# Slots of the work beneath blocks are dealt anew: gathers and scatters one to a slot, over 128 slots

## The chip, the cores and the metric

The kernel runs on one core of a Trainium2 chip. The metric is the device time of one execution in microseconds, and lower is better. The kernel before took 1851.53 us (median of 3 runs, 1841.31 to 1858.38).

## The reference

The program computes two transformer-like layers over x of 8 x 256 tokens with 256 features, all in float32. Each of four steps is followed by a residual and a layer norm:

1. causal attention with 16 heads of 128,
2. a mixture of experts (L0): 32 experts of width 96, the best 6 of them for each token by a sigmoid gate, plus a shared expert of width 192,
3. a state-space step (SSM): an input projection, a causal convolution of 4 taps, a scan with a decay for each of 8 heads, a gate, an RMS norm and an output projection,
4. a mixture of experts (L1): 16 experts of width 176, the best 4 within 2 of 4 groups, plus a shared expert of width 352.

```
x = _layernorm(x + _L0_attn_ref(x, ...))
x = _layernorm(x + _L0_ffn_ref(x, ...))
x = _layernorm(x + _L1_attn_ref(x, ...))
x = _layernorm(x + _L1_ffn_ref(x, ...))
```

## The kernel before

The 2048 tokens are 16 tiles of 128 rows, dealt into two **halves** of 8 tiles and four **quads** (also called pairs, p = 0 to 3) of 4 tiles. Each step of a routed expert layer has three parts. A **scatter** (L650) on GpSimd, an indirect DMA, writes the 128 rows of a tile to the places of one of their choices in a DRAM buffer `xs`, sorted by expert: 6 for each tile in L0, 4 in L1. Then **blocks** of 128 sorted rows are worked on: SyncE loads the expert's weights (640 or 320 KB) and the rows, TensorE turns the rows (L1633) and does gate and up (L426), ScalarE does the silu (L826 for L0, L822 and L823 for L1), VectorE the product `b_act` (L1159 for L0, L1154 and L1155 for L1), TensorE the down projection, ScalarE copies the result (L839), and SyncE stores it to DRAM (`os`). Last, a **gather** (L666) on GpSimd, again an indirect DMA, fetches a tile's results from `os` into `og`, and VectorE's `combine` (L1139, L1142) adds them to x with their weights.

All blocks of both layers form one list, `STREAM`, of 316: blocks 0 to 31 are L0's shared expert, 32 to 110 the routed blocks of L0's first half, 111 to 189 those of its second, 190 to 205 the first half of L1's shared expert, 206 to 252 and 253 to 299 L1's routed blocks by halves, 300 to 315 the rest of L1's shared expert. Each engine's program is a loop over this list, written out in full: at each n it issues its part of the blocks n, n + 1 and n + 2.

The gathers and combines of L0, the layer norm, the whole SSM step, the gating of L1 and L1's scatters lie **beneath** blocks: they are dealt to numbered **slots**. After its part of block n each engine does its part of the slots that `slots_at(n)` gives, in program order. The slots of half h = 0 lie beneath blocks 111 to 189, those of h = 1 beneath blocks 190 to 244. Pair p = 2h + i starts at slot `FRONT[i]`; o = v - FRONT[i] counts from there: layer norm and turn before o = 0, input projection and convolution at o = 1 to 7 (L1256), the eight heads' scans on VectorE at o = 11 to 25 (L1278), their `mixes` on GpSimd two slots later (L681), their products on TensorE two after that (L1604), output and layer norm at o = 33 to 43, gating at 43 to 47, then scatters and the table of L1. Within a slot the engines are tied by semaphores alone; nothing ties an engine to the slot number itself.

On GpSimd the order is: at slot 0 `all_stored`, a wait until all results of the half before are in DRAM; then gathers, mixes, square adds and scatters as the slots give them. A gather waits only for its buffer: `og` holds two tiles (MIX_RING = 2), so the gathers of tile j + 2 wait until tile j is combined. A scatter waits only before the first of a quad, for `placed`.

Of the kernel before, what the change touches and what calls it, by code (L numbers as in the profile page):

```python
# [47 lines left out]
HALVES = 2  # L48
HALF_TILES = TILES // HALVES
# [5 lines left out]
L0 = dict(layer=0, experts=32, width=96, top=6, up=2 * 96)  # L55
L1 = dict(layer=1, experts=16, width=176, top=4, groups=4, top_groups=2, up=3 * P)
# [42 lines left out]
FIRST = {}  # L99
# [53 lines left out]

FRONT = 18, 50
SLOTS = 102
SPAN = (FIRST[0, 1], FIRST["shared", 0]), (FIRST["shared", 0], FIRST[1, 1] - 8)


def slots_at(n):

    for h, (a, b) in enumerate(SPAN):
        if a <= n < b:
            for v in range((n - a) * SLOTS // (b - a), (n - a + 1) * SLOTS // (b - a)):
                yield h, v

GATHERED = 0, 3, 6, 9, 18, 21, 27, 31  # L170
COMBINED = (4, 5), (7, 8), (10, 11), (13, 14), (25, 26), (28, 29), (32, 34), (37, 38)


TAIL = FIRST[1, 1]


def tail_mix(j):

    return TAIL + 8 + 5 * j if j < HALF_TILES else FIRST["shared", 1] + (5, 8, 10, 12)[j - HALF_TILES]


def load_at(n):
# [25 lines left out]
def program(nc, x_rows, x_cols, attn_w, l0_gate, l1_gate, l0_w, l1_w, l0_shared, l1_shared, in_w_rows, ssm_cols, out_w, out):  # L208
    with ExitStack() as ctx:
# [259 lines left out]
        def _(sp):  # L469
# [102 lines left out]
            for n in range(BLOCKS + 1):  # L572
# [8 lines left out]
                for h, v in slots_at(n):  # L581
                    for i in range(2):
                        p, o = 2 * h + i, v - FRONT[i]
                        if o == 5:
# [14 lines left out]
        def _(pool):  # L599
# [60 lines left out]
            def gather(f, t, ks):  # L660

                i = f["layer"] * TILES + t
                if ks[0] == 0:
                    wait(pool, combined, i - MIX_RING + 1)
                for k in ks:
                    pool.indirect_dma_start(og[:, i % MIX_RING, k, :], None, os[f["layer"]][t // HALF_TILES],  # L666
                                            bass.IndirectOffsetOnAxis(ap=back_of[f["layer"]][:, t, k:k + 1], axis=0)).then_inc(og_loaded[i % MIX_RING], 16)
# [23 lines left out]
            for n in range(FIRST[0, 1], BLOCKS):  # L691
                for h, v in slots_at(n):
                    if v == 0:
                        all_stored(L0, h)
                    for j in range(HALF_TILES):
                        if 0 <= v - GATHERED[j] < 3:
                            k = 2 * (v - GATHERED[j])
                            gather(L0, HALF_TILES * h + j, (k, k + 1))
                    for i in range(2):
                        p, o = 2 * h + i, v - FRONT[i]  # L700
                        for hd in range(NH):
                            if o == 13 + 2 * hd:
                                mixes(p, hd)
                        for j in range(1, EJ):
                            if o == 20 + 4 * j:
                                square_add(p, j)
                        if i == 0 and 48 <= o < 64:
                            scatter(L1, p, o - 48)
                        if i and o == 48:
                            scatter(L1, p)  # L710
                if n == tail_mix(0) - 3:
                    all_stored(L1, 0)
                for j in range(HALF_TILES):
                    if n == tail_mix(j) - 3:
                        gather(L1, j, range(L1["top"]))
# [5 lines left out]
        def _(act):  # L721
# [167 lines left out]
            for n in range(BLOCKS):  # L889
# [9 lines left out]
                if n == 10:  # L899
                    scores()  # L900
                for h, v in slots_at(n):
                    for i in range(2):
                        p, o = 2 * h + i, v - FRONT[i]
                        for c in range(DC):
# [933 lines left out]
```

## Time and profile before

| what | value |
|---|---|
| median of 3 runs | 1851.53 us |
| the profiled execution, its own time | 1850.39 us |
| its span in the trace | 1848.6 us |
| TensorE busy | 1493.5 us (81%) |
| VectorE busy | 995.6 us (54%) |
| ScalarE busy | 751.7 us (41%) |
| GpSimd busy | 448.7 us (24%) |
| mean DMA rate | 179 GB/s |

The profiled execution lies 1.1 us below the median, and 1.8 us of its time lie outside the span. In the trace attention ends near 660 us, L0's shared blocks near 786, the routed blocks of its first half near 936, those of the second near 1241, block 252 near 1611, block 299 near 1768, and the rest is the tail. A stretch of the trace is named by its two times in microseconds from the start of the span.

### The profile page before, as it was taken

What the parts mean: (1) busy time and instruction counts of PE and PEld (TensorE: products, weight loads), DVE (VectorE), ACT (ScalarE), POOL (GpSimd) and SP (SyncE); (2) the same over time, 40 slices, a digit from 0 to 9 for tenths busy, and PEclk for the clock granted to TensorE, in tenths of its full rate; (3) what the DMA queues carried; (4) which work ended last, traced back from release to release, by engine and by line L of the source; (5) the groups of instructions that cost most, each with busy time, mean ns of one, the idle gap of its engine ahead of it and who ended that gap; (6) DMA issues with size and microseconds to landing.
All of it is one profiled execution on the core that took longest, in us unless ns stands there. A gap on an engine that the chain in (4) does not pass through costs nothing.

```text
span 1848.6 us, 30360 instructions
## 1 busy us (share of the span) xinstructions
PE 1493.5 (81%) x9344; PEld 1240.5 (67%) x9344; DVE 995.6 (54%) x3299; ACT 751.7 (41%) x2326; POOL 448.7 (24%) x422
## 2 busy tenths in 40 slices
PE   7999999999997342688856888984689998798992
PEld 6988988988986342577745666773456667566661
DVE  5777777777777320161114757542486764154345
ACT  5555655655653100244423436430243633233420
POOL 1000000001000747100033420815342080222133
PEclk9999999999998655799987999995799999899996
DMA  8472461551600214089976755853155586799922
GB/s 301 159 263 68 193 254 39 229 219 50 253 1 1 94 56 156 29 276 313 315 250 185 237 167 162 266 156 122 53 180 180 166 260 193 240 297 309 321 90 74
DMA packets 173078, 331.71 MB, mean 179 GB/s; under 512 B 17280, under 2 KB 85888, under 8 KB 171680
## 3 DMA queue, kind: packets, MB, share of 16 engines
q1 hardware_dynamic: 157600, 288.31, 47.2%
q0 software_dynamic: 15360, 41.96, 6.8%
q8 instruction: 58, 0.95, 0.2%
q14 instruction: 60, 0.49, 0.1%
HBM read 196.41 MB, written 133.27 MB: 178 GB/s over the span
## 4 chain that ended last, share of the span: by engine, by line
PE 49%; DVE 17%; another core or an unknown queue 10%; issue 9%; ACT 7%; DMA 5%; POOL 2%; SPq 1%; DVEq 0%; ACTq 0%; POOLq 0%
PE psum L426 40%; DMA l_os<-b_out 4%; PE psum L1633 2%; DVE x L1142 2%; PE psum L1455 2%; ACT p_sb L766 1%; DVE s_sb L1171 1%; PE psum L1604 1%; PE psum L1466 1%; DVE conv L1256 1%; DVE stats L976 1%; DVE x L990 1%; ACT p_sb L764 1%; ACT kT_hi L742 1%
## 5 line engine op out<-in xcount | busy, mean ns | idle before, releaser
L426 PE MATMUL psum<-xbT,bw 128*96 128x128 f32 (+1 forms) x2392 | 325.7, 285 | 13.0 <-issue 6.8
L426 PEld LDWEIGHTS psum<-xbT,bw 128*96 128x96 f32 (+1 forms) x2392 | 298.5, 186 | 18.9 <-issue 11.2
L666 POOL DMA_INDIRECT og<-l_os,l_back_of x160 | 160.4, 1003 | 510.0 <-DMA l_os<-b_out 282.8
L426 PE MATMUL psum<-bw,b_act 96*128 96x256 f32 (+2 forms) x692 | 222.6, 413 | 72.3 <-ACT b_out L839 27.1
L1159 DVE TENSOR_TENSOR b_act<-psum,b_gated 96x128 f32<-96x128 f32 x190 | 53.9, 285 | 334.9 <-ACT b_gated L826 265.4
L650 POOL DMA_INDIRECT xs<-x,row_of x160 | 165.6, 1035 | 221.0 <-DVE row_of L1062 176.3
L426 PEld LDWEIGHTS psum<-bw,b_act 96*128 96x128 f32 (+2 forms) x692 | 107.8, 196 | 115.5 <-issue 74.8
L426 PE MATMUL psum<-l_shared_w,b_act 128*128 128x256 f32 (+1 forms) x192 | 71.4, 470 | 135.2 <-issue 71.6
L1154 DVE TENSOR_TENSOR b_act<-psum,b_gated 128x128 f32<-128x128 f32 x126 | 36.6, 290 | 254.4 <-ACT b_gated L823 198.2
L614 POOL TENSOR_TENSOR aw_lo<-aw_raw,aw_hi 128x512 fp32r<-128x512 f32 x32 | 41.2, 1291 | 484.7 <-ACT aw_hi L732 484.7
L839 ACT ACTIVATE b_out<-psum 128x256 f32<-128x256 f32 x252 | 96.7, 384 | 139.4 <-PE psum L426 83.8
L815 ACT ACTIVATE xbT<-psum 128x256 f32<-128x256 f32 x252 | 95.9, 380 | 122.0 <-PE psum L1633 110.2
L764 ACT ACTIVATE p_sb<-s_sb,neg_max 128x128 f32<-128x128 f32 x128 | 51.6, 403 | 210.6 <-DVE neg_max L1171 210.6
L426 PEld LDWEIGHTS psum<-l_shared_w,b_act 128*128 128x128 f32 (+1 forms) x192 | 34.0, 221 | 152.1 <-issue 119.7
L826 ACT ACTIVATE b_gated<-psum 96x128 f32<-96x128 f32 x190 | 52.0, 273 | 191.5 <-remote 88.0
L822 ACT ACTIVATE b_gated<-psum 128x128 f32<-128x128 f32 x126 | 35.0, 278 | 223.1 <-PE psum L426 144.3
L426 PE MATMUL psum<-xT_hi,aw_hi 128*128 128x512 f32 x256 | 103.7, 405 | 10.3 <-POOL aw_lo L614 10.0
L1633 PE MATMUL psum<-ident,xb 128*128 128x128 f32 x504 | 106.1, 293 | 5.6 <-ACT xbT L815 4.7
L1633 PEld LDWEIGHTS psum<-ident,xb 128*128 128x128 f32 x504 | 66.1, 148 | 54.0 <-issue 42.1
L1142 DVE SCALAR_TENSOR_TENSOR x<-og,l_mix_of,x 128x256 f32<-128x256 f32 x160 | 87.5, 547 | 27.4 <-DMA og<-l_os,l_back_of 22.2
L426 PE MATMUL psum<-xT_hi,aw_lo 128*128 128x512 f32 x256 | 101.9, 398 | 0.0
L426 PEld LDWEIGHTS psum<-xT,l_shared_w 128*128 128x128 f32 (+1 forms) x640 | 92.7, 212 | 13.4 <-issue 10.8
(217 smaller groups left out, 3726.4 us busy)
## 6 DMA issues: line engine op xcount, KB each, us to landing
xs<-zeros SPq DMA_DIRECT2D x42, 1792.0 KB, 17.4
bw<-l_w SPq DMA_DIRECT2D x94, 640.0 KB
bw<-l_w SPq DMA_DIRECT2D x158, 320.0 KB
xb<-xs SPq DMA_DIRECT2D x252, 128.0 KB
l_os<-b_out SPq DMA_DIRECT2D x124, 256.0 KB
decay_all<-decay_dram SPq DMA_DIRECT2D x32, 384.0 KB
aw_raw<-attn_w SPq DMA_DIRECT2D x8, 1024.0 KB, 6.9
xs<-x,row_of POOLq DMA_INDIRECT x160
```

The lines of the kernel that those rows point to most:

```text
L426: last = nc.tensor.matmul(out_ap, w, m, start=start and n == 0, stop=stop and n == len(pairs) - 1, **kw)
L614: pool.tensor_tensor(aw_lo[:, w], aw_raw[:, w], aw_hi[:, w].bitcast(F32), ALU.subtract).then_inc(aw_split, 1)
L650: pool.indirect_dma_start(xs[q // 2], bass.IndirectOffsetOnAxis(ap=row_of[:, t, k:k + 1], axis=0), x[:, t, :], None) \
L666: pool.indirect_dma_start(og[:, i % MIX_RING, k, :], None, os[f["layer"]][t // HALF_TILES], bass.IndirectOffsetOnAxis(ap=back_of[f["layer" ...
L764: act.activation(p_sb[:, u % 3, 0:P], s_sb[:, u % 2, 0:P], ACT.Exp, bias=neg_max[:, u % 3, 0:1], scale=-1.0, accum_out=row_sum[:, u % 3, 0:1])
L815: act.activation(xbT[:, r % 2].rearrange("p c t -> p (c t)"), psum[:, TURN_BANK, 0:DC * BLOCK], ACT.Copy).then_inc(xbT_ready, 1)
L826: act.activation(b_gated[h, n % 2, 0, :], psum[h, gu_bank(n), 0:P], ACT.Silu).then_inc(b_gated_ready, 1)
L839: act.activation(to, psum[:, DOWN_BANK, 0:D], ACT.Copy).then_inc(b_copied, 1)
L1142: ins = dve.scalar_tensor_tensor(x[:, t, :], og[:, i % MIX_RING, k, :], mix_of[f["layer"]][:, t, k:k + 1], x[:, t, :], ALU.mult, ALU.add)
L1159: dve.tensor_tensor(b_act[h, n % 2, 0, :], psum[h, gu_bank(n), P:2 * P], b_gated[h, n % 2, 0, :], ALU.mult).then_inc(bt_ready, 1)
L1455: last = pe.transpose(psum[:, PT_BANK, i * P:(i + 1) * P], p_sb[:, u % 3, i * P:(i + 1) * P], ident[:])
L1633: last = pe.transpose(psum[:, TURN_BANK, c * BLOCK:(c + 1) * BLOCK], xb[:, r % XB_RING, c * P:(c + 1) * P], ident[:])
```

## The change

The number of slots of a half goes from 102 to 128, and they are no longer spread evenly. `MARKS` gives, for each half, (slot, block) points between which slots are dealt evenly: in half 0, slots 0 to 26 lie beneath the 28 blocks 111 to 138, slots 27 to 109 beneath the 33 blocks 139 to 171, slots 110 to 127 beneath the 18 blocks 172 to 189. In half 1, slots 0 to 26 lie beneath the 24 blocks 190 to 213, slots 27 to 109 beneath the 21 blocks 214 to 234, slots 110 to 127 beneath the 14 blocks 235 to 248. The pairs start 12 slots later (30 and 62 for 18 and 50). A tile's six gathers take six slots of their own, one after another from slot 6j on, and its combine comes in the two slots 6j + 7 and 6j + 8. The scatters of the first pair of a half come at every second slot from o = 48 to 58 and at each from 60 to 69, those of the second pair at each slot from o = 48 to 63, where all 16 stood in the one slot o = 48. In the tail, the combines of tiles 8 to 11 go from the blocks 305, 308, 310 and 312 to 306, 309, 312 and 315. No instruction is added or removed.

```diff
-FRONT = 18, 50
-SLOTS = 102
-SPAN = (FIRST[0, 1], FIRST["shared", 0]), (FIRST["shared", 0], FIRST[1, 1] - 8)
+FRONT = 30, 62
+MARKS = (((0, FIRST[0, 1]), (27, FIRST[0, 1] + 28), (110, FIRST["shared", 0] - 18), (128, FIRST["shared", 0])),
+         ((0, FIRST["shared", 0]), (27, FIRST["shared", 0] + 24), (110, FIRST[1, 1] - 18), (128, FIRST[1, 1] - 4)))
+SLOTS_AT = {}
+for _h in range(HALVES):
+    for (_v, _n), (_w, _m) in zip(MARKS[_h], MARKS[_h][1:]):
+        for _s in range(_v, _w):
+            SLOTS_AT.setdefault(_n + (_s - _v) * (_m - _n) // (_w - _v), []).append((_h, _s))
 def slots_at(n):
-    for h, (a, b) in enumerate(SPAN):
-        if a <= n < b:
-            for v in range((n - a) * SLOTS // (b - a), (n - a + 1) * SLOTS // (b - a)):
-                yield h, v
-GATHERED = 0, 3, 6, 9, 18, 21, 27, 31
-COMBINED = (4, 5), (7, 8), (10, 11), (13, 14), (25, 26), (28, 29), (32, 34), (37, 38)
+    return SLOTS_AT.get(n, ())
+GATHERED = tuple(6 * j for j in range(HALF_TILES))
+COMBINED = tuple((6 * j + 7, 6 * j + 8) for j in range(HALF_TILES))
+SCATTERED = tuple(range(48, 60, 2)) + tuple(range(60, 70)), tuple(range(48, 64))
...
-    return TAIL + 8 + 5 * j if j < HALF_TILES else FIRST["shared", 1] + (5, 8, 10, 12)[j - HALF_TILES]
+    return TAIL + 8 + 5 * j if j < HALF_TILES else FIRST["shared", 1] + (6, 9, 12, 15)[j - HALF_TILES]
...
-                        if 0 <= v - GATHERED[j] < 3:
-                            k = 2 * (v - GATHERED[j])
-                            gather(L0, HALF_TILES * h + j, (k, k + 1))
+                        k = v - GATHERED[j]
+                        if 0 <= k < L0["top"]:
+                            gather(L0, HALF_TILES * h + j, (k,))
...
-                        if i == 0 and 48 <= o < 64:
-                            scatter(L1, p, o - 48)
-                        if i and o == 48:
-                            scatter(L1, p)
+                        if o in SCATTERED[i]:
+                            scatter(L1, p, SCATTERED[i].index(o))
```

## Rows read from the trace of the kernel before

**Rows 1.** Stretches: length, busy PE, PEld, DVE, ACT, POOL, PE clock, DMA share, GB/s
```profile
786.00:936.00 150.00, 129.58 (x962) 115.57 (x961) 44.42 (x165) 71.42 (x240) 0.00 (x0) 1.00 0.93 304
936.00:1002.00 66.00, 36.72 (x189) 31.20 (x188) 22.14 (x67) 15.11 (x47) 35.16 (x36) 0.72 0.69 213
1002.00:1100.00 98.00, 81.48 (x444) 58.77 (x443) 69.05 (x119) 46.76 (x109) 33.55 (x23) 0.95 0.67 201
1100.00:1199.00 99.00, 88.56 (x513) 67.61 (x511) 60.95 (x152) 49.25 (x111) 40.91 (x27) 0.97 0.66 204
1199.00:1241.00 42.00, 35.33 (x226) 31.44 (x225) 19.09 (x106) 15.86 (x42) 2.91 (x3) 0.92 0.49 153
1241.00:1319.00 78.00, 38.06 (x161) 26.88 (x161) 24.05 (x74) 7.67 (x28) 44.99 (x47) 0.67 0.37 119
1319.00:1444.00 125.00, 109.32 (x555) 77.19 (x556) 84.90 (x162) 53.59 (x115) 34.84 (x26) 0.95 0.46 143
1444.00:1526.00 82.00, 76.36 (x434) 54.77 (x432) 58.24 (x134) 37.99 (x91) 40.50 (x27) 0.98 0.77 235
1526.00:1611.00 85.00, 65.65 (x375) 52.08 (x374) 26.61 (x130) 25.20 (x71) 15.42 (x16) 0.88 0.67 211
1611.00:1768.00 157.00, 140.87 (x844) 103.17 (x842) 73.67 (x277) 60.34 (x188) 30.39 (x32) 0.97 0.89 294
1768.00:1849.00 81.00, 45.07 (x248) 32.11 (x248) 39.03 (x122) 11.67 (x39) 31.05 (x32) 0.76 0.24 73
```

**Rows 2.** Timeline of POOL alone: start, duration, line, idle before and its releaser
```profile
942.77 1.00 POOL L666 DMA_INDIRECT og<-l_os,l_back_of  x1 [195.81 <-DMA l_os<-b_out]
...
964.25 0.96 POOL L666 DMA_INDIRECT og<-l_os,l_back_of  x1 [0.30 <-issue]
...
1237.32 0.99 POOL L650 DMA_INDIRECT xs<-x,row_of  x1 [39.28 <-DVE row_of L1062]
...
1257.63 0.98 POOL L666 DMA_INDIRECT og<-l_os,l_back_of  x1 [0.30 <-issue]
...
1271.46 0.95 POOL L666 DMA_INDIRECT og<-l_os,l_back_of  x1 [0.30 <-issue]
...
1567.14 0.99 POOL L650 DMA_INDIRECT xs<-x,row_of  x1 [41.30 <-DVE row_of L1062]
```

**Rows 3.** Timeline of ACT alone: the silu of a block after four long waits
```profile
968.20 0.27 ACT L826 ACTIVATE b_gated<-psum 96x128 f32<-96x128 f32 x1 [7.35 <-remote]
...
1271.88 0.28 ACT L822 ACTIVATE b_gated<-psum 128x128 f32<-128x128 f32 x1 [21.88 <-remote]
...
1308.26 0.28 ACT L822 ACTIVATE b_gated<-psum 128x128 f32<-128x128 f32 x1 [12.17 <-remote]
...
1588.37 0.28 ACT L822 ACTIVATE b_gated<-psum 128x128 f32<-128x128 f32 x1 [9.50 <-remote]
```

**Rows 4.** Two longer stretches, columns as in Rows 1: 83 slots lie in each
```profile
980.70:1232.50 251.80, 210.33 (x1180) 162.14 (x1180) 152.66 (x374) 111.63 (x264) 86.02 (x62) 0.93 0.65 197
1308.90:1558.60 249.70, 221.64 (x1179) 160.27 (x1180) 164.12 (x378) 101.91 (x236) 78.94 (x56) 0.94 0.57 174
```

**Rows 5.** Line L1159 alone, one instruction for each L0 block: length, DVE busy
```profile
786.00:936.00 150.00, 22.71 (x81) 1.00 0.93 304
...
980.00:1232.40 252.40, 18.06 (x64) 0.93 0.65 197
```

**Rows 6.** Line L1154 alone, one instruction for each L1 block: length, DVE busy
```profile
1308.00:1558.00 250.00, 12.66 (x44) 0.94 0.56 174
...
1611.00:1768.00 157.00, 13.50 (x47) 0.97 0.89 294
```

**Rows 7.** Chain that ended last, in order of time: ten shared L1 blocks
```profile
1784.21 27.51 PE psum L426 x160
```

**Rows 8.** Instructions that write tile `og`: duration in ns, least, median, longest
```profile
L666 POOL DMA_INDIRECT og<-l_os,l_back_of x160: 943/949/2467, 942.8 to 1834.5; - x160
```

**Rows 9.** POOL's mixes, groups of instructions, 936 to 1611: busy, mean ns, idle
```profile
L681 POOL TENSOR_TENSOR mix<-mix,gram 128x768 f32<-128x768 f32 x32 | 60.0, 1879 | 141.3 <-DVE mix L1278 140.9
```

## The prediction

> **What bounds the kernel now.** I read the busy times by stretch first. In the two halves that the change touches, 936 to 1241 and 1241 to 1611, TensorE is the busiest engine: 83 to 93% of the stretches 1002 to 1199 and 1319 to 1526, at a granted clock of 0.95 or more. But there are three poor stretches: 936 to 1002, 1241 to 1319 and 1526 to 1611, where it is busy 37 of 66, 38 of 78 and 66 of 85 us at 0.72, 0.67 and 0.88 of its clock [rows 1]. Busy time multiplied by granted clock is TensorE's work at full clock: 26 + 77 + 86 + 33 = 222 us in the 305 of half 0, and 26 + 104 + 75 + 58 = 262 us in the 370 of half 1 [rows 1]. So 83 and 108 us are idle or half speed, more than half of it in those three stretches.
>
> The timelines show what stands there. GpSimd issues indirect DMAs back to back at 1.25 to 1.27 us each: 18 gathers from 942.8 to 965, 16 scatters from 1237.3 and then at once 12 gathers to 1272.4, 16 scatters from 1567.1 [rows 2]. In each such run ScalarE's silu of the next block comes late by 7.4, 21.9 and 9.5 us, and by 12.2 us at 1308 in a later run of gathers, released by nothing that the trace shows, each time within about 3 us of the end of the run or inside its last issue [rows 2, 3]. I don't know why other engines' hand-offs stop in such a run; I take the row as it is: a run of 12 to 18 costs about 10 us, one of 28 about 30.
>
> **The change part by part.** All instructions stay: 96 gathers and 64 scatters of the two halves and their DMAs, and what SyncE issues. Only the order moves, so I price stretches.
>
> A block is worth this: an L0 block among blocks alone takes 150 / 81 = 1.85 us, of which TensorE is busy 129.58 / 81 = 1.60, with the DMA engines 93% busy [rows 1, 5]. A routed L1 block takes 157 / 47 = 3.34 with a combine beside every fifth, TensorE 3.0 [rows 1, 6]; I use 3.1 where no combine lies. A shared L1 block takes 2.75 (27.51 us for 160 records, 16 for each) [rows 7].
>
> Half 0, **slots 0 to 26**, 28 blocks. The first 12 gathers still follow each other at once, since GpSimd is held by the ring and not by slots. Tile 0 is combined beneath block 119, about when these 12 are issued, so tile 2's gathers join on and make 18, as now. Hence as now until 968.5, 32.5 us with 8 blocks done; after it a tile has 6.2 blocks, 11.5 us, for its 6 x 1.25 = 7.5 us of gathers, and no combine waits. 20 blocks at 1.85 are 37: together 69.5 us.
>
> **Slots 27 to 109**, 33 blocks. The same 83 slots (now 15 to 97) took 980.7 to 1232.5, 251.8 us with 64 blocks [rows 4, 5]. Taking out 31 blocks at TensorE's 1.60 leaves 202. The gather stands at 983 to 1002 go, about 8 us (estimate, from the 0.72 clock stretch). Against that, a slot now has 0.4 of a block as cover where it had 0.77. I add 3 us, and come to 197. VectorE would be busy 152.66 - 31 x 0.28 = 144 of them.
>
> **Slots 110 to 127**, 18 blocks at 1.85 = 33. The second pair's 16 scatters have a slot each, but GpSimd has nothing between them and waits only once for `placed`: they remain one run of 16, some 20 us, now beneath L0 blocks. I take 11 us for it, the mean of the 9.5 and 12.2 of [rows 3]. 44 us. Half 0: 69.5 + 197 + 44 = 310.5 against 305, **5.5 us more**.
>
> Half 1, slots 0 to 26, 24 blocks: 16 x 2.75 + 8 x 3.0 = 68. The gathers no longer stand behind 16 scatters, so they start some 8 us after block 189 as at 942.8 and not at 1257.6; tile 8 is combined beneath block 197, when its six have landed. One stand for the run of 12: 10. Together 78, for 24 blocks; now 78 us hold some ten.
>
> Slots 27 to 109, 21 blocks. Now 249.7 us with 44 blocks [rows 4, 6]. Out go 8 shared at 2.75 and 15 routed at 3.0, 67 us: 183. Minus 4 for stands before 1330, plus 6 for lost cover (a slot has 0.25 of a block where it had 0.53): 185, with VectorE busy 164.12 - 23 x 0.58 = 151 of them, 82%. This is the tightest place. Blocks 235 to 252: 18 x 3.1 = 56, plus 12 for the run of 16 scatters, as now: 68. Half 1: 78 + 185 + 68 = 331 against 370, **39 us less**.
>
> SyncE's decay loads now come up to two to an iteration, ahead of the weights of block n + 3 or later, and wait for scans. I cost that at nothing: in the dense part an iteration takes some 9 us in half 1, and the weights lead by three. Without that lead it would be a scan or two a block, 4 us.
>
> The tail: the combines of tiles 8 to 11 come one to three blocks later. The last (2.4 us) then falls behind the last block's product, while gathers that make its hand-offs late may spread out. I take 0, bounds -5 and +5; the 81 us hold only 45 of TensorE [rows 1].
>
> The sum is 5.5 - 39 = -33.5 on 1850.4: 1817, and 1818 on the scale of the median, which lies 1.1 above.
>
> The unknown is the dense part. From below: TensorE at the 83% (work over time) of 1319 to 1444. Its work there is 222 - 46 x 1.6 = 148 and 262 - 68 - 54 = 140 us, so 179 and 169 us instead of 197 and 185: 34 less, 1784. From above: the slots keep the pace of now, 3.03 and 3.0 us each: 252 and 250, which is 120 more. The sum lies nearer the lower end because in the stretches that this work comes from TensorE had little idle time left to give.
>
> A row on GpSimd: a gather takes 0.95 us in the median and up to 2.47 [rows 8]. The Trainium skill, SBUF — State Buffer, section "SBUF: two separate sides", says why this might be: descriptors of such a DMA are written over a port that some VectorE operations lock, and it gives about 3.1 us for a DMA of about 0.6. By that rule alone, packing VectorE's work denser stretches the indirect DMAs beside it. The trace agrees in direction, at 2.47.
>
> **The rivals.**
>
> *Lower end* (0.14): the dense parts run at TensorE's best share and runs of 16 scatters cost little under L0 blocks: 1784 - 11 = 1773. For it: 1444 to 1526 has TensorE 93% busy with VectorE 71%. Against: fewer blocks lie between the dependent steps.
>
> *The slots' own chain becomes the bound* (0.15), the side of slower. In 42 of the 83 slots of a half (for both pairs o = 1 to 6 and 33 to 47) each step needs the one before on another engine: projection, ScalarE, three taps on VectorE, next projection; norm, turn, logits, choice. Now 0.8 and 0.5 of a block cover each. If these slots take 3.3 us and not 2.4 (VectorE's 1.75 a slot and TensorE's work one after the other), it is 42 x 0.9 = 38 us a half, 76 together: 1894. It decides from 2.6 us a slot on, where the gain is used up (33.5 / 84 = 0.4 on those slots, 2.8 there). For it: VectorE at 82% in half 1. Against: at 1444 to 1526, 29 slots and 16 blocks took 82 us, 1.2 us a slot once blocks are taken off.
>
> *Half the gain is given back* (0.16): the sparse ends run at DMA pace and with longer stands. 46 L0 blocks now take the DMA's 1.85 and not TensorE's 1.60, which is counted, but gathers add 128 KB each; if these blocks took 2.2, it is 16 us more, 1834.
>
> *GpSimd is stretched* (0.05): in the dense part 24 gathers and 16 scatters of a half take 2.4 us each, 58 us more on GpSimd. It is busy 74 of 197 us at 1002 to 1199 [rows 1], so most is covered; what shows is tiles 4 to 7, whose six would take 6 x 2.7 = 16 of some 14 us of slots, and the scatters between mixes of 1.88 [rows 9]: some 12 us a half, 1842. This is the case that the rule of the Trainium skill, SBUF — State Buffer, describes.
>
> *The scatters aren't spread* is part of my forecast. If the 16 spread out after all, two stands go, 23 us: 1795, inside my range.
>
> **How the numbers follow.** The forecast (0.50) gives 1818, its own range 1790 to 1836. About 1%, 18.5 us, is what a measurement of this kernel can tell from no change. Faster by more than 1% (below 1833): 0.14, 0.46 of the forecast, and 0.07 of the third rival: 0.67. Within 1%: the rest of the forecast, 0.09 of the third, 0.05 of the fourth, and 0.02 of the chain's mild form: 0.20. Slower: 0.13. The range takes in the lower end and reaches to 1856, where a good part of the chain's case is left out: 1776 to 1856.
>
> **What would show it.** After the change: blocks 111 to 138 take about 70 us, 139 to 171 about 197, 190 to 213 about 78, 214 to 234 about 185; the gathers of half 1 start about 8 us after block 189; two runs of 16 scatters remain, one within blocks 172 to 189, and late silus in them. The granted clock of the start of half 1 rises from 0.67 to above 0.85. I am wrong if blocks 139 to 171 and 214 to 234 take 220 us or more, with VectorE or "issue" ahead of TensorE's waits, or if the runs of indirect DMAs cost nothing now or elsewhere.

## The result, and the profile after

The kernel after takes **1891.1 us** (median, 1886.4 to 1904.9), the kernel before 1855.0 (1841.3 to 1872.0) beside it: ratio **1.022**, interval 1.018 to 1.026. It is slower by 36 us; I had forecast 1818 and a range that ended at 1856. Its profiled execution took 1886.4 us, its span is 1884.5 against 1848.6.

Cut at the blocks that the prediction used as marks (111, 139, 172, 190, 214, 235, 253, 300), the kernel after reads as follows. Columns as in [rows 1].

```profile
931.90:1005.40 73.50, 50.21 (x344) 43.74 (x343) 20.61 (x56) 25.39 (x87) 28.47 (x30) 0.93 0.88 281
1005.40:1222.60 217.20, 163.81 (x804) 121.72 (x802) 146.93 (x354) 86.12 (x173) 79.65 (x56) 0.88 0.48 147
1222.60:1273.00 50.40, 35.82 (x227) 32.09 (x228) 8.22 (x36) 16.11 (x53) 15.38 (x16) 0.78 0.62 198
1273.00:1350.60 77.60, 68.79 (x403) 50.76 (x401) 25.96 (x74) 22.58 (x74) 28.44 (x30) 0.93 0.52 171
1350.60:1571.40 220.80, 171.74 (x790) 120.66 (x788) 147.67 (x349) 75.70 (x153) 75.55 (x56) 0.87 0.45 140
1571.40:1646.40 75.00, 60.45 (x333) 44.90 (x333) 15.75 (x73) 26.07 (x75) 15.39 (x16) 0.83 0.76 246
1646.40:1805.00 158.60, 139.37 (x841) 101.59 (x840) 74.09 (x279) 60.11 (x186) 30.36 (x32) 0.98 0.87 291
1805.00:1884.50 79.50, 44.94 (x248) 32.24 (x248) 38.77 (x120) 11.55 (x39) 30.78 (x32) 0.76 0.25 75
```

Each stretch against its forecast: 73.5 (69.5), **217.2 (197)**, 50.4 (44), 77.6 (78), **220.8 (185)**, 75.0 (68). The six errors are 4.0, 20.2, 6.4, -0.4, 35.8 and 7.0, together 73, as much as lies between 1818 and 1891. Half 0 takes 341.1 us (305.4 before), half 1 373.4 (370.4). The rest is even: 4 us less ahead of block 111, 1.3 more behind block 253.

The forecast of the ends was fair; the middle failed, where the same 83 slots now have half the blocks beneath them. TensorE is busy 164 of 217 and 172 of 221 us there, and its granted clock, the share of full speed that the trace shows, fell from 0.93 and 0.94 [rows 4] to 0.88 and 0.87.

To compare the same slots in every kernel, I take from here on the stretch from the first pair's step sizes to the second pair's row numbers (78 slots; from L1237 to L1065 in the kernel after), and call it the **dense stretch**. Before, with 60 blocks beneath it in half 0 and 42 in half 1:

```profile
1005.50:1236.90 231.40, 198.09 (x1135) 152.18 (x1134) 146.25 (x365) 109.25 (x253) 74.46 (x50) 0.95 0.64 195
1328.60:1566.70 238.10, 211.95 (x1160) 153.95 (x1160) 159.83 (x388) 103.21 (x235) 73.14 (x50) 0.97 0.60 186
```

And after, with 31 and 19:

```profile
1019.10:1224.80 205.70, 158.14 (x782) 117.76 (x781) 140.11 (x330) 83.57 (x166) 73.97 (x50) 0.88 0.47 140
1372.20:1576.70 204.50, 160.89 (x749) 114.78 (x750) 140.92 (x338) 73.79 (x147) 69.86 (x50) 0.87 0.44 137
```

29 blocks fewer took 40 us of TensorE's busy time away but only 25.7 us of time, 0.89 us a block; 23 fewer took 51 us away and gave 33.6, 1.46 a block. I had credited 1.60 and 2.9 (67 us for 23 blocks).

The timeline of GpSimd alone answers to [rows 2]:

```profile
938.91 0.99 POOL L671 DMA_INDIRECT og<-l_os,l_back_of  x1 [193.40 <-DMA l_os<-b_out]
...
952.73 0.95 POOL L671 DMA_INDIRECT og<-l_os,l_back_of  x1 [0.31 <-issue]
964.30 0.95 POOL L671 DMA_INDIRECT og<-l_os,l_back_of  x1 [10.62 <-DVE x L1145]
...
1225.27 0.96 POOL L655 DMA_INDIRECT xs<-x,row_of  x1 [26.91 <-DVE row_of L1065]
...
1244.25 0.96 POOL L655 DMA_INDIRECT xs<-x,row_of  x1 [0.30 <-issue]
...
1275.86 0.98 POOL L671 DMA_INDIRECT og<-l_os,l_back_of  x1 [30.64 <-issue]
```

A slot of its own does not spread a DMA where GpSimd has nothing else to do. The first 12 gathers of a half stand 1.25 us apart, in half 0 the next come in sixes whenever a tile was combined, and the second pair's 16 scatters are one row from 1225.3 to 1245.2. The timeline of ScalarE alone shows the late silus, as in [rows 3]:

```profile
952.48 0.27 ACT L829 ACTIVATE b_gated<-psum 96x128 f32<-96x128 f32 x1 [6.02 <-remote]
...
1235.18 0.27 ACT L829 ACTIVATE b_gated<-psum 96x128 f32<-96x128 f32 x1 [5.30 <-remote]
...
1247.86 0.27 ACT L829 ACTIVATE b_gated<-psum 96x128 f32<-96x128 f32 x1 [8.76 <-remote]
...
1284.38 0.28 ACT L825 ACTIVATE b_gated<-psum 128x128 f32<-128x128 f32 x1 [4.42 <-remote]
...
1599.75 0.28 ACT L825 ACTIVATE b_gated<-psum 128x128 f32<-128x128 f32 x1 [7.40 <-remote]
```

The long one of 21.9 us is gone with the row of 28, as forecast; stands of 4 to 9 us remain.

### The profile page after: what moved, and what is told of

Same layout as the page of the kernel before. It is cut to its first block, busy times and chain, and to the rows that moved or that the text cites. A ratio compares the mean times of both kernels' runs of the same rounds, so it can differ in the third digit from the quotient of the medians.

```text
span 1884.5 us, 30365 instructions
## 1 busy us (share of the span) xinstructions
PE 1508.9 (80%) x9344; PEld 1251.1 (66%) x9344; DVE 995.6 (53%) x3299; ACT 751.6 (40%) x2326; POOL 442.9 (23%) x422
## 4 chain that ended last, share of the span: by engine, by line
PE 48%; DVE 16%; issue 10%; another core or an unknown queue 8%; ACT 7%; DMA 5%; POOL 4%; SPq 1%; DVEq 0%; ACTq 0%; POOLq 0%
PE psum L431 40%; DMA l_os<-b_out 4%; PE psum L1636 2%; PE psum L1458 2%; ACT p_sb L769 1%; POOL mix L686 1%; POOL xs L655 1%; DVE x L1145 1%; DVE stats L979 1%; PE psum L1469 1%; DVE s_sb L1174 1%; DVE x L993 1%; DVE conv L1259 1%; POOL og L671 1%
## 5 line engine op out<-in xcount | busy, mean ns | idle before, releaser
L431 PE MATMUL psum<-xbT,bw 128*96 128x128 f32 (+1 forms) x2392 | 330.1, 287 | 14.4 <-issue 7.4
L671 POOL DMA_INDIRECT og<-l_os,l_back_of x160 | 156.3, 977 | 587.8 <-DMA l_os<-b_out 307.2
L655 POOL DMA_INDIRECT xs<-x,row_of x160 | 161.6, 1010 | 193.5 <-DVE row_of L1065 148.9
L842 ACT ACTIVATE b_out<-psum 128x256 f32<-128x256 f32 x252 | 96.6, 383 | 145.7 <-PE psum L431 77.6
L431 PE MATMUL psum<-l_shared_w,b_act 128*128 128x256 f32 (+1 forms) x192 | 65.1, 435 | 95.5 <-DVE b_act L1162 61.9
L431 PE MATMUL psum<-xT_hi,aw_lo 128*128 128x512 f32 x256 | 102.1, 399 | 0.0
L431 PE MATMUL psum<-xT_lo,aw_hi 128*128 128x512 f32 x256 | 101.6, 397 | 0.0
L431 PE MATMUL psum<-xT,l_shared_w 128*128 128x128 f32 (+1 forms) x640 | 96.4, 305 | 0.0
```

Source lines behind the costliest of these rows:

```text
L431: last = nc.tensor.matmul(out_ap, w, m, start=start and n == 0, stop=stop and n == len(pairs) - 1, **kw)
L655: pool.indirect_dma_start(xs[q // 2], bass.IndirectOffsetOnAxis(ap=row_of[:, t, k:k + 1], axis=0), x[:, t, :], None) \
L842: act.activation(to, psum[:, DOWN_BANK, 0:D], ACT.Copy).then_inc(b_copied, 1)
```

## The experiments

All ratios are to the kernel before, on the same chip, with a 95% interval. The experiments ran on three chips, on which the kernel before took 1852 to 1861 us, and the kernel after was not timed again beside them: a distance to its 1891 is good to some 10 us. Where an experiment leaves out a part of the computation, this is named with it, and only its time is read. A dense stretch comes from one trace; those of two kernels with the same marks (after and `one_slot`, before and `tail_alone`) differ by up to 3 us. "Dense stretch a / b" means half 0 / half 1.

### Where the slots lie, and whether GpSimd may run ahead

**`even`**: the 128 slots spread evenly, which undoes the packing.

```
-MARKS = (((0, ..), (27, FIRST[0, 1] + 28), (110, FIRST["shared", 0] - 18), (128, ..)), ...
+MARKS = (((0, FIRST[0, 1]), (128, FIRST["shared", 0])), ((0, FIRST["shared", 0]), (128, FIRST[1, 1] - 4)))
```

> The changed kernel, but with its 128 slots dealt evenly over the blocks of each half (one stretch of marks instead of three). Theory A (the slots' own chain is the bound where they are dense, so that a block beneath them costs only 0.9 us in half 0 and 1.5 us in half 1): slots 27 to 109 get 18 more blocks in each half, 17 and 26 us more, and the ends lose 18 x 1.85 = 33 and 18 x 2.8 = 50 us, less about 12 us for gathers that come closer: some 30 us faster than the changed kernel, about 1861 us, ratio 1.005. Rival B (the loss comes from the new places of gathers, scatters and tail combines, not from the density): stays at 1.02.

Measured: 1883.8 us, 1.011 (1.006 to 1.016); dense stretch 223.4 / 239.0 with 48 / 36 blocks. In between, and 23 us short of theory A: the packing accounts for a third to a half of the loss (23 us over its own kernel before are left of 36; by the ratios 1.1% of 2.2%), the rest was there without it.

**`paced`**: the kernel after, but GpSimd issues a gather or a second-layer scatter of a slot only when block n - 2 has its output product.

```
                         if 0 <= k < L0["top"]:
+                            pool.wait_ge(b_down_done, n - 1)
                             gather(L0, HALF_TILES * h + j, (k,))
...
                         if o in SCATTERED[i]:
+                            pool.wait_ge(b_down_done, n - 1)
                             scatter(L1, p, SCATTERED[i].index(o))
```

> The changed kernel with one wait more before each L0 gather and each L1 scatter on GpSimd: it waits until the block before the last one is through its down projection (a constant count of b_down_done), so that they really go out about one to a slot. Theory C (a run of indirect DMAs back to back stops the hand-offs of the other engines): the late silus of 7 to 22 us go, blocks 172 to 189 take 35 us instead of 50, blocks 111 to 138 some 8 us less, half 1 some 20 us less: 30 to 45 us faster than the changed kernel, about 1855 us, ratio 1.00. Rival D (each indirect DMA costs its share wherever it stands, or the late silus have another cause): within 8 us of the changed kernel, ratio 1.02.

Measured: 1856.0 us, **0.996** (0.992 to 0.999), 35 us less than the kernel after, or 40 to 50 if each is taken against the kernel before on its own chip. The stretches of blocks 111 to 138, 172 to 189 and 190 to 213:

```profile
933.70:998.60 64.90, 51.12 (x346) 45.42 (x345) 20.66 (x57) 26.00 (x86) 27.96 (x29) 0.92 0.96 313
1217.60:1254.80 37.20, 31.55 (x227) 28.72 (x228) 8.33 (x37) 15.68 (x53) 15.39 (x16) 0.95 0.79 268
1254.80:1323.50 68.70, 65.98 (x402) 48.74 (x401) 25.99 (x74) 22.82 (x74) 28.41 (x29) 0.98 0.56 183
```

They fell from 73.5, 50.4 and 77.6 us, with blocks 235 to 252 (67.7 for 75.0) by 38 us in all, while both packed stretches grew a little (219.0 and 223.6 for 217.2 and 220.8). The 16 scatters now take 28 us and not 20, two or so to a block from the fifth on, as the timeline of GpSimd shows:

```profile
1220.25 0.96 POOL L655 DMA_INDIRECT xs<-x,row_of  x1 [27.54 <-DVE row_of L1067]
...
1233.60 0.96 POOL L655 DMA_INDIRECT xs<-x,row_of  x1 [1.71 <-PE psum L431]
1235.13 0.96 POOL L655 DMA_INDIRECT xs<-x,row_of  x1 [0.57 <-issue]
...
1247.30 0.96 POOL L655 DMA_INDIRECT xs<-x,row_of  x1 [0.57 <-issue]
```

The longest wait of a silu released by nothing that the trace shows is 2.2 us in these stretches. So the stands come with the rows of indirect DMAs, and holding GpSimd to the blocks ends them; slots alone don't. Rows of four to seven at 1.25 us still stand there in `paced`, with no longer wait than that.

**`even_paced`**: both edits.

> Both edits: 128 slots dealt evenly, gathers and scatters tied to the blocks. A and C: both gains add, 1891 - 30 - 35 = 1826 us, ratio 0.985. A alone: 1.005. C alone: 1.00. Neither: 1.02.

Measured: 1854.6 us, 0.996 (0.993 to 0.999). The two don't add: pacing gives 29 us here too, but once the rows are broken up, packing and even spreading cost the same. The expectation missed by 28 us.

**`one_slot`**: the second pair's 16 scatters back in one slot, `(48,) * 16` for `tuple(range(48, 64))`.

> The kernel after, with the 16 scatters of the second pair of each half put back into one slot (48) as in the kernel before. GpSimd has no work between them, and in the kernel after they ran 1.27 us apart in one row all the same, so the theory says no change: within 3 us of the kernel after, ratio 1.018 to 1.024, blocks 172 to 190 at 50 us, 235 to 253 at 75 us. Rival (the spread over 16 slots costs or gains by itself, since the row starts or ends elsewhere): 5 us or more either way in these two stretches.

Measured: 1895.3 us, 1.022 (1.017 to 1.026); blocks 172 to 189 take 50.5 us and 235 to 252 74.7, as in the kernel after. This part of the change does nothing that can be measured.

**`tail_alone`**: the kernel before with the change's `tail_mix`, `(6, 9, 12, 15)` for `(5, 8, 10, 12)`.

> The kernel before with the change's tail alone (combines of tiles 8 to 11 beneath blocks 306, 309, 312 and 315). My prediction took 0, bounds -5 and +5 us: ratio 0.997 to 1.003. If the last combine falls wholly behind the last block: +2.4 us. If the hand-offs of the last blocks are freed: -5 us.

Measured: 1862.2 us, 0.9995 (0.997 to 1.002). The tail costs nothing, as forecast.

### What holds the dense stretch

**`after_lesspe`** takes away work of TensorE beneath the packed slots: one of the two chunks of each gate and up product is left out.

```
-for c in range(DC)
+for c in range(1 if 139 <= n < 172 or 214 <= n < 235 else DC)
```

> The changed kernel, but the gate and up products of the blocks beneath the dense slots (139 to 171, 214 to 234) take only the first of their two chunks of 128 features, so this part of the computation is left out: TensorE has 33 x 0.47 + 21 x 0.7 = 30 us less to do there. Theory A (the slots' own chain is the bound): under 10 us faster than the changed kernel, about 1885. Rival E (TensorE is the bound there, as my sum had it): 25 to 30 us faster, about 1863.

Measured: 1891.7 us, 1.018 (1.013 to 1.024), dense stretch 206.7 / 207.2:

```profile
1022.50:1229.20 206.70, 151.32 (x662) 108.12 (x661) 139.52 (x330) 83.12 (x166) 74.13 (x50) 0.85 0.46 140
1373.70:1580.90 207.20, 161.91 (x644) 111.52 (x645) 141.70 (x338) 74.01 (x147) 68.51 (x50) 0.81 0.43 135
```

Nothing is gained. But the cut did not take 30 us of TensorE's time away: it is busy 7 us less in half 0 and 1 us more in half 1, because its granted clock fell from 0.88 and 0.87 to 0.85 and 0.81. So the run shows that less work for TensorE in the blocks buys no time here. It doesn't show what less time of TensorE would buy: the products of the slots themselves got slower.

**`before_lesspe`** does the same to the kernel before, over its blocks.

> The kernel before, with the gate and up products of its blocks 123 to 186 and 198 to 242 cut to the first of their two 128-row chunks (part of the computation is left out; the output projections stay). That takes about 0.47 us of TensorE from each 64-row-wide block of half 0 and 0.7 us from each of half 1, some 60 us in all; in the kernel after the same cut over its 54 dense blocks gained nothing. Theory T (in the kernel before TensorE sets the pace only in the stretches where it was busy over 96% of the time: about 16 of the blocks of half 0 and 13 of half 1 lie there): 15 us less, 1838, ratio 0.992. Rival U (TensorE set the pace of all of before's dense slots, as my prediction assumed when it priced a block at 1.60 and 3.0 us): 40 to 60 us less, about 1800, ratio 0.972. Rival W (TensorE's time is not what a block costs even there; the hand-offs between engines are): within 4 us of the kernel before.

Measured: 1839.7 us, 0.993 (0.990 to 0.997), dense stretch 230.5 / 226.2:

```profile
1003.90:1234.40 230.50, 190.81 (x900) 140.73 (x899) 147.72 (x364) 109.37 (x254) 74.80 (x50) 0.85 0.63 195
1325.90:1552.10 226.20, 193.55 (x917) 130.65 (x917) 157.37 (x388) 102.75 (x235) 73.20 (x50) 0.92 0.61 195
```

That is 13 us, which theory T had at 15; but they came nearly all from half 1 (11.9, against 0.9 in half 0), where T had split them about evenly. The cut took some 53 us off TensorE's work at full clock (busy time multiplied by granted clock, an estimate from these rows), but only 7 and 18 us off its busy time, since the clock fell from 0.95 and 0.97 to 0.85 and 0.92. In half 1, 18 us less of TensorE gave 12; in half 0, 7 us less gave 1. So TensorE's work sets the pace in a part of half 1 at most, and the clock takes back about half of what is cut.

**`after_taps1`** and **`before_taps1`** cut VectorE's taps, the multiply-adds of the convolution, from three to one; two are left out.

```
-for e in range(1, TAPS):
+for e in range(TAPS - 1, TAPS):
```

> The changed kernel with one of the three multiply-adds of each convolution job on VectorE (L1259) in place of three; two taps are left out of the computation. VectorE has 20 x 2 x 0.75 = 30 us less, all in slots o = 2 to 6. Theory A: these slots are a chain of projection, ScalarE, VectorE, next projection, so it gets 20 to 30 us faster than the changed kernel, about 1866. Rival E: TensorE is the bound, under 8 us, about 1885.

> The kernel before with the same two taps left out, 30 us less for VectorE. Theory A: TensorE, with twice as many blocks beneath these slots, is the bound, so it gains less than the changed kernel does: 5 to 15 us, ratio about 0.995. If it gains as much as the changed kernel (25 us, ratio 0.987), the chain is as much the bound before as after.

Measured: 1889.6 us, 1.018 (1.012 to 1.024), dense stretch 206.3 / 203.6, and 1845.3 us, 0.996 (0.992 to 0.999), dense stretch 230.8 / 238.9. My theory A wanted 20 to 30 us in the kernel after and fell. VectorE is busy 14 and 12 us less in the two dense stretches, and these are no shorter beyond 1 us.

**`after_lesscomb`** cuts VectorE's mixing among the scans: four of the six gathered results of the last three tiles of a half are left out.

```
                 for k in ks:
+                    if f["layer"] == 0 and t % HALF_TILES >= 5 and k % 3 < 2:
+                        continue
```

It aims at this stretch of the kernel after, from the first scan of a pair to its eighth, where VectorE has hardly a gap:

```profile
1048.80:1088.60 39.80, 28.66 (x139) 20.34 (x138) 38.34 (x58) 9.09 (x23) 21.16 (x12) 0.87 0.55 164
```

> The kernel after, with the mixing of the last three token tiles of each half (tiles 5 to 7 and 13 to 15 of layer 0) cut from six gathered experts to the third and sixth (part of the computation is left out: 24 VectorE operations of 0.72 us, two thirds of them in the stretch from the first to the eighth scan of the first pair of each half, where VectorE was busy 38.3 of 39.8 us and 36.2 of 40.5 us). Theory V (VectorE is the bound of that stretch): the stretch falls from 39.8 and 40.5 us to 33.5 to 35, and the run by 10 to 14 us, ratio to before about 1.014. Rival L (the relay from TensorE over GpSimd's multiply and back sets a head's time; VectorE only happens to be full): stretch over 38 us, run within 4 us of the kernel after (1.020).

Measured: 1891.4 us, 1.018 (1.014 to 1.023). The scans took 36.8 and 37.3 us for 39.8 and 40.5: half of what theory V wanted, and the run gained nothing. VectorE at 96% looked like a bound, and this cut was worth 3 us of 40.

**`after_halfmix`** halves GpSimd's multiply (L686), the link between VectorE's scan and TensorE's product; the other half is left out.

```
-pool.tensor_tensor(mix[:, g % MIXES], mix[:, g % MIXES], gram[:], ALU.mult)
+pool.tensor_tensor(mix[:, g % MIXES, 0], mix[:, g % MIXES, 0], gram[:, 0], ALU.mult)
```

> The kernel after with GpSimd's multiply of the decay rows by the gram matrix over one of its two halves, 384 of 768 columns (part of the computation is left out): 32 operations of 1.8 to 3.9 us become 0.9 to 2, and one link of the relay VectorE scan, GpSimd multiply, TensorE product grows shorter. Theory F: the stretches from first to eighth scan fall by 0.5 to 1 us for each of 8 heads (39.8 to about 34, 34.3 to about 29), the run by 15 to 30 us, 1863 to 1875, ratio 1.01. Rival N (GpSimd's multiply is covered by the three buffers of mixes; the slots' pace is set elsewhere): within 5 us of the kernel after, ratio 1.018 to 1.023.

Measured: 1878.5 us, 1.016 (1.012 to 1.019), dense stretch 195.8 / 199.8; the first pairs' scans took 34.0 and 37.1 us. GpSimd was busy only 74 of 206 us there, and yet its cut is the only one that alone shortened a half by more than 2 us: by 9.9 and 4.7 us for 17.5 and 15.5 us of work. The run gained 10 to 13 us, a little less than the 15 to 30 of theory F.

**`after_threecuts`**: the cuts of `after_lesspe`, `after_taps1` and `after_lesscomb` at once.

> The kernel after with all three cuts at once (part of the computation is left out: one of two chunks of the gate and up products of blocks 139 to 171 and 214 to 234; one of the three taps of each convolution on VectorE; two thirds of the mixing of the last three tiles of each half). Theory F (a floor of hand-offs and of the links that none of these touch): dense slots still 195 to 203 us a half (205.7 and 204.5 in the kernel after), run 1875 to 1888. Rival M (the bound goes from engine to engine, and each cut alone only uncovered the next): the cuts add to what each engine lost in its own stretches, 15 us or more from each half, run 1850 to 1862, ratio 1.002.

Measured: 1868.8 us, 1.011 (1.008 to 1.014); dense stretch:

```profile
1016.80:1213.20 196.40, 147.69 (x662) 105.79 (x661) 119.20 (x299) 82.87 (x166) 73.61 (x50) 0.86 0.48 147
1356.80:1553.70 196.90, 149.35 (x641) 102.38 (x642) 121.92 (x306) 73.51 (x147) 68.69 (x50) 0.86 0.45 142
```

No engine is busy over 76% of the time now, and the slots still take 196 us. The stretches are as F said; the run is 6 us under F's range and 7 over M's. Some of the bound does go from engine to engine (each cut alone gave between -3 and 2 us a half, the three 9 and 8), but most of it is left.

**`bare`**: the marks at slot 27 at blocks 161 and 226, so that 10 and 8 blocks lie beneath the dense stretch.

```
-(27, FIRST[0, 1] + 28) ... (27, FIRST["shared", 0] + 24)
+(27, FIRST[0, 1] + 50) ... (27, FIRST["shared", 0] + 36)
```

> The kernel after with only 11 blocks of half 0 and 9 of half 1 beneath the 83 dense slots, where it has 33 and 21 (the marks at slot 27 moved back to blocks 161 and 226; the others stand). Theory F (a floor: the slots' own relay takes 200 to 206 us a half however few blocks lie beneath): from the first pair's step sizes to the second pair's row numbers 198 to 206 us in both halves, and the 22 and 12 blocks put outside cost their 2.0 and 3.1 us each: some 45 and 35 us more, 1950 to 1975, ratio 1.055. Rival S (each block beneath adds its 0.9 and 1.5 us down to none): 188 and 187 us, 1940, ratio 1.045. Rival B (a block costs 1.60 and 3.0 us, as the prediction had it): 170 and 165 us, 1900, ratio 1.025.

Measured: 1959.0 us, 1.061 (1.055 to 1.067); dense stretch:

```profile
1063.10:1260.70 197.60, 131.75 (x530) 91.42 (x529) 133.75 (x309) 61.44 (x102) 73.11 (x50) 0.80 0.27 82
1438.30:1642.90 204.60, 144.42 (x556) 98.80 (x556) 137.75 (x316) 61.12 (x103) 72.96 (x50) 0.78 0.27 87
```

That is the floor of these slots: 197.6 and 204.6 us with next to no blocks, as theory F said (198 to 206), and not the 188 and 187 or the 170 and 165 of its rivals. It is a floor at a lower clock, though: 0.80 and 0.78 of full speed, where it was 0.95 and 0.97 before. The same 160 products of the input projection, which belong to the slots, show what that costs, here before and in `bare`:

```profile
L426 PE MATMUL psum<-xT,in_w 128*128 128x512 f32 x160 | 79.7, 625 | 10.4 <-DVE conv L1256 10.4
L431 PE MATMUL psum<-xT,in_w 128*128 128x512 f32 x160 | 92.0, 714 | 15.0 <-DVE conv L1259 13.5 <-ACT xT L751 1.5
```

They are 12 us longer over both halves, 83.2 us in the kernel after. At full clock all of TensorE's work in the first stretch of `bare` would be 0.80 x 131.8 = 105 us (an estimate), so up to 26 of the 198 us can be due to the clock; how much of that lies on the slots' chain was not measured.

### Versions that beat both

**`tuned`**: paced, with the marks moved in, so that fewer slots are packed as closely: 41 and 27 blocks beneath the dense stretch.

```
-(27, FIRST[0, 1] + 28), (110, FIRST["shared", 0] - 18) ... (27, FIRST["shared", 0] + 24), (110, FIRST[1, 1] - 18)
+(27, FIRST[0, 1] + 26), (110, FIRST["shared", 0] - 9) ... (27, FIRST["shared", 0] + 22), (110, FIRST[1, 1] - 12)
```

> The changed kernel with gathers and scatters tied to blocks (as in the paced kernel) and other marks: in half 0 the slots 0 to 26 beneath 26 blocks, 27 to 109 beneath 44, 110 to 127 beneath 9; in half 1 beneath 22, 29 and 8. Theory A: a block moved from an end, where it costs 1.85 or 2.8 to 3.1 us, to the dense slots, where it costs 0.9 or 1.5, saves the difference: half 0 about 317 us and half 1 about 343 in place of 321 and 360 of the paced kernel: 20 us faster than that, about 1838, ratio 0.988. If density doesn't matter: as the paced kernel, 0.996.

Measured: **1829.8 us**, 0.986 (0.981 to 0.991), faster than both kernels; dense stretch:

```profile
1016.30:1216.50 200.20, 165.54 (x897) 125.71 (x898) 138.46 (x340) 92.75 (x196) 72.22 (x50) 0.93 0.57 174
1319.80:1540.60 220.80, 182.99 (x901) 130.57 (x900) 146.71 (x355) 87.41 (x181) 71.01 (x50) 0.91 0.52 160
```

In half 0, ten blocks more than in the kernel after lie beneath it, and it takes 5.5 us less, at a clock of 0.93 for 0.88.

**`tuned2`**: the same idea further, marks at +22, -6 and +19, -9 (48 and 33 blocks).

> As the paced kernel with the marks moved in, but further: the 83 dense slots lie over 51 blocks in half 0 (block 133 to 184) and 31 in half 1 (209 to 240), where the kernel that ran at 0.986 had 44 and 25, the kernel after 33 and 21, and the kernel before about 60 and 42. By the slopes read so far (a block beneath dense slots adds 0.9 us in half 0 and 1.5 us in half 1, a block outside costs about 1.9 and 3.1 us at the front of a half, where gathers accompany it) it takes 7 us from half 0 and 9 us from half 1 against that kernel if its front and back slots come no dearer: 1814. Rival (the front slots, now 27 over 22 and 19 blocks, and the scatters, 18 slots over 6 and 5 blocks, become the bound of their stretches): 1826 to 1845, no gain over the kernel with 44 and 25.

Measured: 1834.3 us, 0.989 (0.983 to 0.994), dense stretch 219.6 / 225.2. No better than `tuned`, so its rival held.

## Why the prediction was wrong

The dense stretch of each kernel, by the blocks beneath it:

| | `bare` | after | `tuned` | `tuned2` | `even` | before |
|---|---|---|---|---|---|---|
| half 0, blocks | 10 | 31 | 41 | 48 | 48 | 60 |
| us | 197.6 | 205.7 | 200.2 | 219.6 | 223.4 | 231.4 |
| TensorE busy | 131.8 | 158.1 | 165.5 | 183.6 | 184.1 | 198.1 |
| granted clock | 0.80 | 0.88 | 0.93 | 0.89 | 0.90 | 0.95 |
| half 1, blocks | 8 | 19 | 27 | 33 | 36 | 42 |
| us | 204.6 | 204.5 | 220.8 | 225.2 | 239.0 | 238.1 |
| TensorE busy | 144.4 | 160.9 | 183.0 | 194.2 | 209.1 | 212.0 |
| granted clock | 0.78 | 0.87 | 0.91 | 0.93 | 0.90 | 0.97 |

(`tuned` and `tuned2` are paced, the others aren't. With the marks of the kernel after, `paced` takes 206.4 and 206.1; with those of `even`, `even_paced` takes 219.5 and 236.6.)

**The step that failed** is "Taking out 31 blocks at TensorE's 1.60 leaves 202", and in half 1 "Out go 8 shared at 2.75 and 15 routed at 3.0, 67 us". It supposes that a block costs the slots its TensorE time. From 60 to 31 blocks the stretch of half 0 gave 0.89 us a block for my 1.60, and from 42 to 19 that of half 1 gave 1.46 for my 2.9. The slots take about 200 us by themselves, in whose gaps blocks ride nearly free: from 31 to 10 blocks half 0 gave 8 us more, and half 1 none from 19 to 8. Higher up a block costs more, but there is no one price: from 41 blocks (`tuned`) to 60, half 0 adds 31.2 us, 1.64 a block, of which 19.4 come with the first seven blocks, and in half 1 it is 34.5 us from 19 to 36 and nothing from there to 42. That 1.64 is the size of a block's TensorE time doesn't make it that: `before_lesspe` took TensorE work off these blocks, and half 0 gave 0.9 us. In half 0 the change went past the point up to which removing blocks pays (of the paced kernels, 41 blocks take 200.2 us and 31 take 206.4) and laid them where, by my own prices, each costs its full 1.85 us, in half 1 3.1. My sums with their 3 and 6 us for lost cover were 20 and 36 too low.

**What was misread.** "TensorE had little idle time left to give" came from its busy share, 83 to 93% [rows 1]. `before_lesspe` took some 53 us of work at full clock off that, which was 26 us of busy time, and gained 13. Nor had the sum a term for the clock, which fell from 0.95 and 0.97 to 0.88 and 0.87. Work at full clock was no lower bound to steer by either: "179 and 169 us" for 83 slots lie below what 78 of them take with 10 and 8 blocks. The measured 217 and 221 lay above the middle between these bounds and those from above, 252 and 250; I had put my sum near the lower end, and that turned the sign.

**The rival that came true** in sign and size is the slots' own chain (1894 for 1891), to which I gave 0.15. Its place was half right: I had left the 15 scan slots of each pair out of its 42, and those of the first pairs are the slowest, 39.8 and 40.5 us for 14 slots, 2.8 a slot (the second pairs take 34.3 and 37.0). So 1894 beside 1891 is in part luck. Its means is not borne out: I priced VectorE's work and TensorE's in a row, yet cutting either gave nothing, and cutting both (`after_threecuts`) leaves 196 us. Since the clock gave most of TensorE's cut back, its part in the chain is not excluded. Its "against", 1.2 us a slot at 1444 to 1526 once blocks are taken off, was the failed price again. The rival that half the gain is given back came true in part, in the ends of half 0: blocks 111 to 138 and 172 to 189 took 10.4 us more than forecast, 123.9 us or 2.7 a block, with longer stands; paced they take 102.1, 2.2 a block.

**Right**: the stretches at the start of half 1 (77.6 for 78, clock 0.93 for "above 0.85"), the gathers of half 1 no longer behind scatters, the row of 16 scatters unspread, the tail at nothing, SyncE's decay loads at nothing: VectorE waited 1.3 us for them over both halves. The gathers of half 1 started 4.9 us after block 189, not 8.

**Runs of indirect DMAs.** The size of the stands was fair (5.3 + 8.8 us in blocks 172 to 189, for 11), but the one at the start of half 1 was less than half of its price (4.4 us, for 10), so that the 77.6 for 78 there is partly luck; what I missed is that all of them could be had by pacing: 35 us, as much as I had forecast for the whole change.

**GpSimd stretched** did not come: one gather of the kernel after takes 3.76 us, but only one is that long, and VectorE waited 11.6 us in all for gathers against 22.2 before. The views, instructions that write `og`, and below it GpSimd's timeline at that gather:

```profile
L671 POOL DMA_INDIRECT og<-l_os,l_back_of x160: 941/947/3758, 938.9 to 1870.4; - x160
```

```profile
1060.25 3.76 POOL L671 DMA_INDIRECT og<-l_os,l_back_of  x1 [0.30 <-issue]
1064.03 3.57 POOL L686 TENSOR_TENSOR mix<-mix,gram 128x768 f32<-128x768 f32 x2
```

In the chain of waits, cut to the first pair's scans, that gather is still the longest piece: the last of a tile's six, now one to a slot between multiplies, for whose landing VectorE's combine waits, and VectorE's next scan queues behind it.

```profile
1060.25 8.59 DMA og<-l_os,l_back_of
```

VectorE stood idle for it for 0.45 us only: until 1068.5 it was busy with the multiply of 4.04 us that the last section shows and the addition behind it.

**What stays open.** The floor of about 200 us a half is shown (`bare`, `after_threecuts`). Of its links only GpSimd's multiply is measured, at 5 to 10 us a half for half its work. How the rest divides over hand-offs, the convolution's steps and TensorE's lower clock is open: no run held the clock up while blocks were taken away, so a chain that is long because its products run at the lower clock is a rival to one of hand-offs that none of these runs rules out. Nor is the reason known for which other engines' hand-offs stop beside a row of indirect DMAs.

## What to carry to other kernels

Before you credit the removal of filler work, measure what the chain beneath it takes with next to no filler; busy shares of 90% don't tell, since filler fills gaps. Of the four paced versions the best had 41 blocks in half 0, where the slots still took their 200 us, and 27 in half 1, where they took 221 for the floor's 205. When an experiment takes work off TensorE, read its busy time and clock again: here 53 us less work was 26 us less time. An in-order queue with nothing else in it ignores the slots that a schedule gives it: if its instructions are to be spread, they need a wait on what they are to be spread over.

## What the hardware showed

- **Long rows of indirect DMAs come with late hand-offs of other engines, and pacing ends them.** Twelve to 28 of them 1.25 us apart left ScalarE waiting 4 to 22 us; paced to about two to a block, the 16 scatters 1.3 to 3.1 us apart, they left at most 2.2. In TensorE's clock: 0.78 in the 50 us of the kernel after with the scatters, 0.95 in the 37 us of `paced`.
- **VectorE's instructions grow longer beside GpSimd's.** VectorE's 128x512 multiply of two SBUF operands takes 0.69 us at its shortest and 4.04 at its longest; the longest one coincides with two of GpSimd's multiplies:

```profile
1063.35 0.73 DVE L1289 SCALAR_TENSOR_TENSOR y<-conv,cols,psum 128x512 f32<-128x512 f32 x1
1064.12 4.04 DVE L1292 TENSOR_TENSOR y<-y,silu_gate 128x512 f32<-128x512 f32 x1
1068.08 0.41 DVE L1142 TENSOR_TENSOR x<-x,acc 128x256 f32<-128x256 f32 x1
```

  It ends at 1068.2, when GpSimd's two (1064.03, 3.57 us) are over at 1067.6. The Trainium skill, SBUF — State Buffer, section "SBUF: two separate sides", states that such an operation of VectorE and one of GpSimd that reads SBUF take a shared pair of ports as an exclusive lock, and whoever comes second waits for the whole instruction. The trace agrees: it lasts about as long as the rest of the other engine's two plus its own 0.69 (3.48 + 0.69 = 4.17), though the page speaks of one instruction and this wait spans two. By the page's rule, part of VectorE's 96% among the scans is waiting that shows as busy time. That would explain why less work on it gained so little, and less on GpSimd more; no run here shows how large that part is.
- **TensorE's clock takes back part of a gain.** With fewer blocks beneath the slots of half 0 its granted clock fell from 0.95 to 0.88 and, in `bare`, to 0.80: it was at its lower level of 1.2 GHz more of the time. The 160 products of the input projection took 79.7, 83.2 and 92.0 us in these three kernels. In `before_lesspe` a cut of some 53 us of work took 26 us off the busy time.
